# Head of a fused two-layer cross-attention kernel: low halves of three weights on GpSimd, value projections in chunks between maxima

**Trace summary.** One profiled execution on the slowest core, in us unless ns is written; L12 is line 12 of the kernel. 1 busy time (PEld: TensorE's weight loads), 2 busy tenths in 40 slices (PEclk: granted clock), 3 DMA queues, 4 the chain that ended last, 5 costly groups with the idle time before them and its releaser, 6 DMA issues.

```text
span 1493.6 us, 26005 instructions
## 1 busy us (share of the span) xinstructions
PE 1416.5 (95%) x8048; PEld 569.7 (38%) x8048; DVE 1024.1 (69%) x1961; ACT 656.0 (44%) x1301; POOL 302.7 (20%) x303
## 2 busy tenths in 40 slices
PE   5789899999999999999999999999999999998988
PEld 4332334343343434343343434343443434342333
DVE  6735477786868676786868676776868676775644
ACT  4433443536354543536354543526354544525322
POOL 5002121222221121222222121212222121210201
PEclk9998899999999999999999999999999999999999
DMA  9760405041150505041240505041240505031000
GB/s 304 162 182 1 127 12 149 19 116 55 58 127 17 155 11 154 12 125 45 74 112 16 155 11 155 11 128 42 88 101 14 154 11 155 11 70 40 8 32 29
DMA packets 95106, 121.22 MB, mean 81 GB/s; under 512 B 18528, under 2 KB 55904, under 8 KB 95072
## 3 DMA queue, kind: packets, MB, share of 16 engines
q1 hardware_dynamic: 93200, 119.07, 28.4%
q10 hardware_dynamic: 1872, 1.72, 0.4%
HBM read 66.67 MB, written 22.22 MB: 60 GB/s over the span
## 4 chain that ended last, share of the span: by engine, by line
PE 74%; DVE 12%; issue 6%; ACT 5%; DMA 1%; SPq 1%; ACTq 0%; DVEq 0%; POOL 0%
PE pair L1447 42%; PE pair L1545 5%; PE pair L1601 4%; PE pair L1585 3%; PE pair L1589 3%; PE pair L1571 3%; PE pair L1641 2%; DVE XH L1152 2%; PE pair L1676 2%; PE pair L1680 2%; DVE mx L1050 2%; ACT Pr L759 1%; PE pair L1660 1%; PE pair L1460 1%; PE pair L1620 1%
## 5 line engine op out<-in xcount | busy, mean ns | idle before, releaser
L1447 PE MATMUL pair<-XH,W 128*128 128x512 f16 x1536 | 360.1, 379 | 2.2 <-DVE XH L1152 1.6
L1050 DVE TENSOR_REDUCE mx<-pair 128x2 f32<-128x308 f32 x512 | 227.2, 470 | 109.9 <-PE pair L1545 109.2
L1447 PEld LDWEIGHTS pair<-XH,W 128*128 128x128 f16 x1536 | 148.6, 98 | 161.5 <-DVE XH L1158 3.7
L1447 PE MATMUL pair<-AT,WQ 128*128 128x512 f16 x768 | 192.8, 379 | 1.0 <-DVE WQ L985 0.7
L1447 PE MATMUL pair<-WO,AO 128*128 128x512 f16 x768 | 187.2, 381 | 3.5 <-POOL AO L648 3.4
L751 ACT ACTIVATE Pr<-pair 128x512 f32<-128x512 f32 x256 | 143.6, 604 | 69.8 <-PE pair L1571 68.0
L648 POOL TENSOR_TENSOR AO<-ybuf,AO 128x512 f16<-128x512 f32 x64 | 87.0, 1370 | 336.1 <-ACT AO L765 336.1
L1115 DVE TENSOR_REDUCE mx<-pair 128x2 f32<-128x308 f32 x256 | 116.0, 476 | 51.7 <-PE pair L1641 50.8
L1545 PE MATMUL pair<-img,Qs 128*128 128x308 f16 x512 | 126.8, 298 | 8.0 <-DVE mx L1050 5.8
L652 POOL TENSOR_TENSOR ry<-msy,mhalf 128x1 f32<-128x1 f32 x64 | 42.4, 672 | 417.3 <-DVE msy L1091 417.3
L798 ACT ACTIVATE Pr<-pair 128x512 f32<-128x512 f32 x160 | 88.6, 595 | 74.6 <-PE pair L1665 66.5
(11 more groups left out here) (173 smaller groups left out, 1973.3 us busy)
## 6 DMA issues: line engine op xcount, KB each, us to landing
Qst<-Qs SPq DMA_DIRECT2D x192, 128.0 KB, 10.0
xin<-x SPq DMA_DIRECT2D x16, 1024.0 KB, 8.0
xt_in<-xt SPq DMA_DIRECT2D x16, 1024.0 KB, 10.5
xres<-x SPq DMA_DIRECT2D x16, 1024.0 KB, 5.3
out<-outb SPq DMA_DIRECT2D x64, 256.0 KB, 2.0
Q1st<-Q1s SPq DMA_DIRECT2D x192, 32.0 KB, 1.8
img<-stacks_d SPq DMA_DIRECT2D x12, 154.0 KB, 9.9
values_d<-Pr ACTq DMA_DIRECT2D x1, 1344.0 KB, 5.4
```

The source lines that it names most:

```text
L1050: dve.tensor_reduce(mx[:, s, 4 * m + 2 * half:4 * m + 2 * half + 2], ring_f[bank_f(f"m{n}")][:, 0:UNIT].rearrange("p (h k) -> p h k", h=2) ...
L1447: ins = pe.matmul(dst, lhs(p, c), rhs(q, c), start=c == 0 and n == 0, stop=c == chunks - 1 and n == len(PASSES) - 1)
```

**Starting point.**

| what | value |
|---|---|
| time, median of 3 runs | 1494.88 us (1493.21 to 1495.93) |
| profiled execution, time | 1495.35 us |
| profiled execution, span | 1493.6 us |
| TensorE (PE) matmul busy | 1416.5 us, 95% |
| VectorE (DVE) busy | 1024.1 us, 69% |
| ScalarE (ACT) busy | 656.0 us, 44% |
| GpSimd (POOL) busy | 302.7 us, 20% |
| mean granted TensorE clock | 0.987 of full speed |

**Reference program.**

```python
def layer0(query, context, Wq, Wk, Wv, Wo, g_q, g_c, g_out):       # 16 heads of 32
    q_norm, c_norm = rmsnorm(query, g_q), rmsnorm(context, g_c)
    Q, K, V = split_heads(q_norm @ Wq), split_heads(c_norm @ Wk), split_heads(c_norm @ Wv)
    attn = softmax(Q @ K.T * hd ** -0.5)
    return rmsnorm(query + merge_heads(attn @ V) @ Wo, g_out)

def layer1(Q, K, V, W_q, W_k, W_v, W_o, w1, b1, w2, b2):            # 8 heads of 16, K = V = the raw context
    Qh, Kh, Vh = split_heads(Q @ W_q), split_heads(K @ W_k), split_heads(V @ W_v)
    X = Q + merge_heads(softmax(Qh @ Kh.T / 4) @ Vh) @ W_o
    return relu(X @ w1.T + b1) @ w2.T + b2 + X

out = layer1(layer0(x, ctx, ...), ctx, ctx, ...)
```

**Modification.**

- ScalarE first scales `wq`, `wv` and `wo` in place in float32 (four chunks), then copies the four high halves from that; GpSimd subtracts to get the low halves, where VectorE did before. `wk`, `w1`, `w2` and the small weights stay as they were.
- VectorE starts the key chains right after the row mask; the low half of `small_k` and the copy `ct` of the context's rest come later.
- TensorE: the value projections are split by chunk of 128 input rows and set between the maxima of tile 0: batch 1 between the first eight, batch 2 between the second, batch 3 and the rest rows between the third, those of layer 1 between the fourth. The query projections now precede them. The extra matmul before each maximum of tile 0 goes, and 20 extra matmuls before the first query become 6. The spread of x moves ahead of one key projection.
- ScalarE takes `wo` and `w1` before the value rows of batch 1, and `w2` before those of batch 2. The load of `w2` also waits for the low half of `wv`.

The lists of step names, which follow this order, are left out of the diff.

```diff
--- before.py
+++ after.py
...
@@ -548,7 +549,7 @@
 
             load_x(0)
             sp.wait_ge(pre_act, PRE_ACT.upto(0, "wq3"))
-            sp.wait_ge(pre_dve, PRE_DVE.upto(0, "wq3"))
+            sp.wait_ge(pre_pool, PRE_POOL.upto(0, "wq3"))
             load_weight("w1")
             store_keys()
             sp.wait_ge(pool_zero, 4)
@@ -560,6 +561,8 @@
             sp.wait_ge(pre_act, PRE_ACT.upto(0, "small_o"))
             sp.wait_ge(pre_dve, PRE_DVE.upto(0, "small_o"))
             keep_x(0)
+            sp.wait_ge(pre_act, PRE_ACT.upto(0, "wv3"))
+            sp.wait_ge(pre_pool, PRE_POOL.upto(0, "wv3"))
             load_weight("w2")
             sp.wait_ge(stacks_out, 16 * 4)
             load_keys0(0)
@@ -635,6 +638,12 @@
             pool.memset(V1s[:, :, :, D1:2 * D1], 1.0).then_inc(pool_zero, 1)
             pool.wait_ge(pool_zero, 5)
 
+            def weight_lo(n):
+                dst = BIG[n][2]
+                for c in range(C):
+                    pool.wait_ge(pre_act, PRE_ACT.upto(0, f"{n}{c}"))
+                    pool.tensor_tensor(dst(1, c), stage[n][:, c, :], dst(0, c), ALU.subtract).then_inc(pre_pool, 1)
+
             def norm_x(f):
                 pool.wait_ge(dve_f, DVE_F.upto(f, "ms"))
                 pool.tensor_tensor(r1[:, :], ms[:, :], mhalf[:, :], ALU.pow).then_inc(pool_f, 1)
@@ -675,7 +684,12 @@
                     for n in range(4):
                         add_b2(b_, n)
 
-            step(0, None, None)
+            norm_x(0)
+            weight_lo("wq")
+            for n in range(4):
+                x_lo(0, n)
+            for n in ("wv", "wo"):
+                weight_lo(n)
             pool.wait_ge(late_in, 48)
             step(1, 0, None)
             step(2, 1, 0)
@@ -694,6 +708,16 @@
                 for c in range(C):
                     act.activation(dst(0, c), stage[n][:, c, :], ACT.Copy,
                                    scale=WS if g is None else g[:, c:c + 1]).then_inc(pre_act, 1)
+
+            def weight_scaled_hi(n):
+                _, g, dst = BIG[n]
+                act.wait_ge(weight_in[n], 16)
+                for c in range(C):
+                    act.activation(stage[n][:, c, :], stage[n][:, c, :], ACT.Copy,
+                                   scale=WS if g is None else g[:, c:c + 1]).then_inc(pre_act, 1)
+                for c in range(C):
+                    act.wait_ge(pre_act, PRE_ACT.upto(0, f"{n}_f{c}"))
+                    act.activation(dst(0, c), stage[n][:, c, :], ACT.Copy).then_inc(pre_act, 1)
 
             def small_hi(n):
                 act.wait_ge(small_in[n], 16)
@@ -921,15 +945,15 @@
             act.wait_ge(pre_act, PRE_ACT.upto(0, f"sq{B}"))
             for s in range(SUB):
                 norm_x(0, s)
-            small_hi("small_k")
-            weight_hi("wq")
+            weight_scaled_hi("wq")
             key_hi(0)
             for c in range(C):
                 x_hi(0, c)
+            small_hi("small_k")
             key_hi(1)
             key_hi(2)
             small_hi("small_v")
-            weight_hi("wv")
+            weight_scaled_hi("wv")
             key_hi(3)
             small_hi("small_q")
             small_hi("small_o")
@@ -942,13 +966,13 @@
             act.wait_ge(pre_dve, PRE_DVE.upto(0, "kl3"))
             q_hi(0, 0)
             q_hi(0, 1)
-            weight_hi("wo")
             value_rows(0)
+            weight_scaled_hi("wo")
+            weight_hi("w1")
             value_rows(1)
-            weight_hi("w1")
             q_hi(0, 2)
+            weight_hi("w2")
             value_rows(2)
-            weight_hi("w2")
             q_hi(0, 3)
             value_rows(3)
             store_values()
@@ -1352,12 +1376,6 @@
             dve.scalar_tensor_tensor(rmask[:, :, KM:SK], inv[:, :, KM:SK], 0.5,
                                      psum[1][:, 0:P].rearrange("p (b k) -> p b k", b=B)[:, :, PAD:KP],
                                      ALU.is_lt, ALU.mult).then_inc(pre_dve, 1)
-            small_lo("small_k")
-            dve.wait_ge(pre_pool, PRE_POOL.upto(0, f"cl{C - 1}"))
-            for q in range(2):
-                ins = dve.tensor_copy(CTr[:, q, :, :].rearrange("p c (b k) -> p c b k", b=B),
-                                      CT[:, q, :, :].rearrange("p c (b k) -> p c b k", b=B)[:, :, :, REST:SK])
-            ins.then_inc(pre_dve, 1)
             done("rm")
             done("cntr")
             key_chain(0)
@@ -1365,10 +1383,9 @@
                 x_normed(0, c)
             key_lo(0)
             key_chain(1)
-            weight_lo("wq", 0, 2)
+            small_lo("small_k")
             key_lo(1)
             key_chain(2)
-            weight_lo("wq", 2, 4)
             key_lo(2)
             key_chain(3)
             small_lo("small_v")
@@ -1379,54 +1396,34 @@
                                          pairs[2][:, :, 0:UNIT].rearrange("p h (b k) -> p h b k", b=2), par[:, a:a + 1],
                                          K1s[:, :, 0, a, :].rearrange("p (h b) k -> p h b k", h=2),
                                          ALU.mult, ALU.subtract).then_inc(pre_dve, 1)
+            q_lo(0, 0)
+            q_lo(0, 1)
+            dve.wait_ge(pre_pool, PRE_POOL.upto(0, f"cl{C - 1}"))
+            for q in range(2):
+                ins = dve.tensor_copy(CTr[:, q, :, :].rearrange("p c (b k) -> p c b k", b=B),
+                                      CT[:, q, :, :].rearrange("p c (b k) -> p c b k", b=B)[:, :, :, REST:SK])
+            ins.then_inc(pre_dve, 1)
             dve.wait_ge(pre_pool, PRE_POOL.upto(0, "ve"))
             dve.tensor_copy(VE[:, :, D:D + 3 * 33 + 1:33], mcol[:, :].unsqueeze(2).to_broadcast([P, B, 4])).then_inc(pre_dve, 1)
             dve.tensor_tensor(VE[:, :, D + P:D + P + 4], mrem[:, :].unsqueeze(2).to_broadcast([P, B, 4]),
                               quad[:, :].unsqueeze(1).to_broadcast([P, B, 4]), ALU.mult).then_inc(pre_dve, 1)
-            weight_lo("wv")
             small_lo("small_q")
             small_lo("small_o")
-            q_lo(0, 0)
-            q_lo(0, 1)
-            weight_lo("wo")
-            maxima(0, 0)
...
+            for n in range(8):
+                maxima(0, n)
             weight_lo("w1")
             q_lo(0, 2)
-            maxima(0, 8)
...
+            for n in range(8, 16):
+                maxima(0, n)
             weight_lo("w2")
             q_lo(0, 3)
-            maxima(0, 16)
...
+            for n in range(16, 24):
+                maxima(0, n)
             rest_rows()
-            maxima(0, 18)
...
+            for n in range(24, 32):
+                maxima(0, n)
             value_rows1()
-            maxima(0, 24)
...
+            dve.wait_ge(pre_pool, PRE_POOL.upto(0, f"wo{C - 1}"))
             dve.wait_ge(late_in, 48)
             step(1, 0, None)
             dve.wait_ge(values1_out, 16 * (B + 1))
@@ -1476,24 +1473,30 @@
                                           lambda q, c: CT[:, q, c, cols], c, C)
                 ins.then_inc(pre_pe, 1)
 
-            def values_of(b):
+            def values_of(b, k):
                 bank = psum[(6, 7, 2, 3)[b]]
+                if k == 0 and b in (0, 2):
+                    dve_done(f"kt{2 + b // 2}")
                 if b == 0:
-                    dve_done("wv3")
-                if b == 2:
-                    dve_done("kt3")
-                split_matmul(bank[:, :], lambda p, c: CT[:, p, c, b * SK:b * SK + KM], lambda q, c: WKV[:, 1, q, c, :],
-                             C).then_inc(pre_pe, 1)
-
-            def values_of_rest():
-                dve_done("k1l1")
-                split_matmul(psum[4][:, :], lambda p, c: CTr[:, p, c, :], lambda q, c: WKV[:, 1, q, c, :], C).then_inc(pre_pe, 1)
-
-            def values_of_layer1():
-                for b in range(B):
-                    ins = split_matmul(psum[5][:, b * P:(b + 1) * P], lambda p, c: CT[:, p, c, b * SK:b * SK + KM],
-                                       lambda q, c: WKV1[:, 1, q, c, :], C)
-                ins.then_inc(pre_pe, 1)
+                    pe.wait_ge(pre_pool, PRE_POOL.upto(0, f"wv{k}"))
+                ins = split_chunk(bank[:, :], lambda p, c: CT[:, p, c, b * SK:b * SK + KM], lambda q, c: WKV[:, 1, q, c, :], k, C)
+                if k == C - 1:
+                    ins.then_inc(pre_pe, 1)
+
+            def values_of_rest(k):
+                if k == 0:
+                    dve_done("ct")
+                ins = split_chunk(psum[4][:, :], lambda p, c: CTr[:, p, c, :], lambda q, c: WKV[:, 1, q, c, :], k, C)
+                if k == C - 1:
+                    ins.then_inc(pre_pe, 1)
+
+            def values_of_layer1(b):
+                ins = split_matmul(psum[5][:, b * P:(b + 1) * P], lambda p, c: CT[:, p, c, b * SK:b * SK + KM],
+                                   lambda q, c: WKV1[:, 1, q, c, :], C)
+                if b == B - 1:
+                    ins.then_inc(pre_pe, 1)
+
+            def values_of_layer1_rest():
                 act_done("ve0")
```

(86 more changed lines are left out.)

**Estimate beforehand.** The prediction priced only the start of tile 0's first scores: 94 + 16.5 = 110.5 against 103.6, plus 6.9 us, less half a us for removed keep-busy matmuls, carried to the end: 1501.2 us, range 1494.5 to 1507.

**Effect.** The kernel now needs 0.56% more time.

| what | before | after |
|---|---|---|
| time, median of 5 runs each, on the same chip | 1493.21 us (1492.31 to 1495.93) | 1501.79 us (1500.59 to 1502.96) |
| ratio to before | | 1.0056, 95% interval 1.004 to 1.0072 |
| profiled execution, time | 1495.35 us | 1501.71 us |
| profiled execution, span | 1493.6 us | 1499.9 us |
| TensorE matmul busy | 1416.5 us | 1403.0 us |

The account below looks back on a forecast made before the run.

Parts of the forecast that it names:

- strongest way to the other side: Head: w2 lands early, fourth-query maxima follow at 71, last projection ends at 82, scores 98.3, time 1489.6; faster given 0.15.
- the key store comes at 47 instead of 49.04, and w2 near 77.5: Head: key chains close sooner without low halves of wq and wv on VectorE; w2's load follows the store through the queue.
- the 8 of the forecast: Head, TensorE: first maxima, no longer behind two value projections, were to start about 8 us earlier.
- the limit that the prediction had named and priced too low: Head, ScalarE: eight copies for wv instead of four (2.54 us) precede the last key copy, keeping the key store at 47.
- ScalarE's copy of the fourth query group stands behind w2, and TensorE stands until 80.5: Head: TensorE finishes the fourth query by about 70, then idles until about 80.5, as w2 lands near 77.5.
- 13.4 us from there to the last projection, 2.5 of them for the low clock: Head, TensorE after the wait: 6.5 us maxima and value chunks, about 4.4 layer-1 parts, 2.5 clock; last projection near 94.
- The clock term: Head, TensorE after the wait for w2: 2.5 us added, as a comparable wait had a granted clock of 0.66.
- the scores begin 16.5 us after the last projection: Head: twelve stacking transfers wait for the last projection; the 16.5 us measured before is kept, giving scores at 110.5.
- carry the shift to the end: Behind the head: work order is untouched, so the shift of tile 0's first scores, plus 6.9 us, reaches the end.
- The half us that it took off for the extra matmuls that go: Head, TensorE: half a us taken off the forecast for the keep-busy matmuls removed.

**Why the prediction was right, and where its steps missed.**

The prediction was 1501.2 us, slower, within 1494.5 to 1507. It came out at 1501.79 us against 1493.21, ratio 1.0056. The main cause is the one that it named; most of its steps missed in size, and some of the misses cancel.

**The main cause.** The change put the last value projections behind the wait for the weight w2, and the twelve transfers that stack the queries wait for the last projection. TensorE has nothing to do for 11.85 us (72 to 83.9), the last projection ends at 95.9 instead of 87.1, and tile 0's scores start at 111.57 instead of 103.60: 8.0 us later. It is shown from both sides. With the projections put back ahead of the maxima alone, so that they fill the wait, the last one ended at 81.8 and the kernel took 1.0012 times the time before (0.9999 to 1.0024), though w2 landed no sooner (80.37). With TensorE's order left as changed and only the split of w2 moved behind the fourth query, it ended at 83.8 and the ratio was 0.9984 (0.9972 to 0.9996). That is the condition of the prediction's strongest way to the other side, which had put the last projection at 82 and the scores at 98.3; they started at 100.94. Moving work to GpSimd bought nothing while ScalarE and VectorE still had w2 ahead of that query; what it is worth by itself no run separates.

**Step "the key store comes at 47 instead of 49.04, and w2 near 77.5" was wrong.** The store was issued at 50.22, and w2 landed at 79.84. The first maxima started at 56.5 instead of 61.9, 5.4 us earlier and not the 8 of the forecast; they now wait for the load of keys that follows the store. The prediction took the low halves off VectorE and priced nothing for them on GpSimd, but GpSimd's subtraction slows what VectorE does beside it. VectorE began its first key chain 3.3 us earlier than before (23.49 against 26.75), and four of the chain's operations, of 128x154 with two inputs in SBUF, then took 4.81 us next to four of GpSimd's of 4.73 us in all; they took 1.25 us when GpSimd was held back. That is one VectorE operation for each of GpSimd's, and the head start was gone. The Trainium skill has this, in "SBUF — State Buffer", section "Who interferes with whom": a VectorE instruction with two SBUF inputs contends with a GpSimd one that reads SBUF, and the ports that the two share are an exclusive lock. The traces agree (1.20 us an operation against 0.31). It isn't always VectorE that is held: at 46.7 us one of its operations took its usual 0.68 us, and GpSimd's beside it 1.90. The kernel before has it already, with 2.10 us for the four in its second chain beside GpSimd's low half of x. Holding GpSimd back made the second chain take 4.79 us instead, and the time stayed at 1.0053 (1.0032 to 1.0073): the slowing is real, but a shift of the work doesn't buy it back.

That first chain isn't what makes the key store late, though. The fourth chain still ended 0.6 us earlier than before. The 1.2 us by which the store came later arose behind it: ScalarE's eight copies for wv held the copy of the last keys until 47.91 (before: 47.46), which is the limit that the prediction had named and priced too low, and the low half of the keys took 1.55 us beside GpSimd instead of 0.80. Nor did w2 follow the store: it landed only 0.2 us later than before, and at 80.33 with the store at 49.69. Of the six variants none had it before 80.3, at stores between 49.69 and 50.35. What sets its landing stays open.

**Step "ScalarE's copy of the fourth query group stands behind w2, and TensorE stands until 80.5" was right in kind.** It stood until 83.87. What it waits for is not the copy on ScalarE itself but VectorE's low half, which reads the PSUM bank that the second of the last sixteen maxima needs: w2's copies, the query's copy and its low half take 4.0 us from the landing on, where the prediction took 3.

**Step "13.4 us from there to the last projection, 2.5 of them for the low clock".** Measured 12.0. One of the eight maxima and its chunk were already done at 71, before the wait, which alone is 0.8 us at the full clock. The clock term was right: the granted clock was 0.56 from 80 to 90 us, three matmuls of a chunk took 1.28 us at first and 0.65 later, and with TensorE kept busy through the wait the stretch from w2's landing to the last projection shrank from 16.1 to 13.7 us, 2.4 less. That is no more than a part: the ratio was still 1.0042 (1.0027 to 1.0057).

**Step "the scores begin 16.5 us after the last projection".** Measured 15.6, of the same build. The prediction took it as one block. It is the issue of twelve stacking transfers (7.8 us), six stores, then the transfer of the negated maxima, issued at 108.13 and landed 3.4 us later. With that transfer moved ahead of the six stores the scores started at 106.98, so these stores stand in their way. The length of the issue isn't fixed: for the same twelve it was 7.80 to 11.38 us in these runs.

**Step "carry the shift to the end" was the one that hid most.** Of 8.0 us at the first scores 6.1 were left at the next tile's stack, and 6.3 at the end of the span. How much is given back goes with where TensorE's low clock falls after it has waited. In the changed kernel the clock was 0.50 (1.2 GHz of 2.4) for the 8 us after the start of the scores, in the first 5 of which it takes turns with ScalarE anyhow, and 1.00 from there on. Before, the idle time ahead of the scores was shorter (2.38 us against 9.46); the clock was still 0.98 in the first 2.7 us and 0.50 from 106.3 to 115.6, so that more of the low stretch fell on the value matmuls, of which eight take 1.93 us at that clock and 1.06 at the full one (three such eights before, not a whole one after). The Trainium skill, "TensorE: Matmul & The Clock Gate", section "HAM oscillation — how this bites in real kernels", tells of this pattern, in which a wait for data drops the clock and the work behind it starts cold; the clock of 0.50 behind the wait of 9.46 us agrees.

| kernel | scores start, us | clock 0.50 after that | from there to tile 1's negated maxima, us |
|---|---|---|---|
| before | 103.60 | from 2.7 to about 12 us | 64.73 |
| changed | 111.57 | 8 us | 62.82 |
| changed, projections ahead of the maxima | 103.76 | 16 us | 66.79 |
| changed, w2 split behind the query | 100.94 | 8 us | 62.75 |
| changed, stacking transfers from the rest rows on | 111.03 | 7.5 us | 62.57 |
| changed, TensorE kept busy through the wait for w2 | 109.91 | 8 us | 63.13 |
| changed, GpSimd held back | 111.52 | 14 us | 65.49 |
| changed, negated maxima ahead of the stores | 106.98 | 16 us | 67.17 |

The longer the low clock lasts, the longer the stretch. The last row is the plainest: 4.6 us won at the scores, 4.35 lost in the step behind them, 1.004 (1.0026 to 1.0053) in time. That the forecast met the time within 0.6 us is in part luck. At the scores it had 6.9 us where 8.0 were measured: w2 2.3 us too early, the way from it to the restart 1.0 too short, and the two stretches behind that 1.4 and 0.9 too long. Its sum had no term for what comes behind the scores, where 1.9 were given back. And it counted from a time before of 1494.88, which with two more runs became 1493.21, so that the shift of 6.3 us that it forecast stands against 8.6 of the medians (6.4 of the two profiled executions). The half us that it took off for the extra matmuls that go no run isolates. What decides between 8 and 14 to 16 us of low clock the runs don't settle, and that the clock and nothing else makes the difference in the last column is argued from the rows, not tested. The executions around each median differ by 2 to 8.5 us, so that effects of 2 us (the earlier stack, the kept clock) show in the traces but not clear of the interval in the times.

**What to carry to other kernels.**

Before filling work is moved from ahead of a wait to behind it, look at what the last piece of that work releases: here the projections looked free between the maxima, but a chain of transfers was waiting for them, and the wait that they had covered came open. Offloading to GpSimd is to be priced on VectorE too, operation by operation, wherever GpSimd reads SBUF beside a VectorE operation with two inputs there. And a gain of a few us at one point is not yet a gain at the end, when TensorE starts again from an idle stretch: read the granted clock behind the restart in both traces.

**What the hardware showed unexpectedly.**

- After an idle stretch of 4 to 11 us ahead of the scores the granted clock stayed at 0.50 for about 8 us in some kernels and for 14 to 16 us in others, with nearly the same work on TensorE in the first 8 (34 matmuls, 7.2 to 7.3 us busy). Between these kernels the step behind differs by up to 4.6 us.
- VectorE operations of 0.31 us each took about 1.2 us each beside GpSimd operations of 1.2 us (4.81 us for four against 1.25).
- The issue of the same twelve stacking transfers by the sync engine took 7.80, 7.81, 8.53, 8.93, 9.06 or 11.38 us.
